# One activation load moved from the SyncE queue to the GpSimd queue in the in-projection of a fused eight-core kernel

## The chip, the cores and the metric

The kernel runs on the 8 cores of one Trainium2 chip. Every core works on its own two sequences of the batch of 16, with the same program and no exchange between cores. The time is the device time in microseconds (us) of the slowest core.

## The reference, cut to what matters

Two layers are computed, each an "attention" part and an FFN part, both with a residual. The change touches the attention part of the second layer, which is a Mamba block:

```python
xn = _layernorm(x, ln_g, ln_b)
xz = xn @ W_in                                   # 1024 -> 4096
xh, z = (xz[..., :D_INNER], xz[..., D_INNER:])   # D_INNER = 2048
xc = jax.nn.silu(_causal_depthwise_conv(xh, conv_w, conv_b))   # 4 taps in time
dbc = xc @ W_x                                   # 2048 -> 96
dt = jax.nn.softplus(dbc[..., :DT_RANK] @ W_dt + b_dt)
y = _selective_scan(dt, Bm, Cm, xc, A) + D * xc  # 16 states
out = (y * jax.nn.silu(z)) @ W_out
```

The other three parts (multi-head attention, a gated FFN with dequantized integer weights, a linear layer with a pooled low-rank term) are not changed.

## The kernel before

The program is built by a small class that records, for each buffer, who wrote and read it last, and puts a semaphore wait in front of an instruction wherever ranges overlap. A range is computed by `fp_of` (L19) as one interval over all partitions of a tensor, so two column slices of one tensor that lie side by side count as overlapping. Each engine runs its instructions in the order in which the program wrote them. `p.dma(..., q="qs")` issues a transfer from SyncE (SP in the profile), `q="qg"` from GpSimd (POOL); a transfer waits at its issuing engine, and what is behind it on that engine waits too. Each queue rotates over 16 semaphores, and a transfer also waits for the one 16 places earlier on its queue (L267, L268).

The four parts run one after the other with a barrier between them. The Mamba part (`block2_body`) runs twice, for batch b = 0 and 1, in these stages: layer norm and transposes into `bfB`; the in-projection with the convolution; the selective scan; the out-projection.

The in-projection is the loop `for ot in range(32)` (L901), one output tile of 128 channels by 2048 times per iteration:

- eight weight tiles of 128x128 are loaded on SP into two slots `wst` (two slices of `fB5`, L856) and cast by VectorE (DVE) into `wsb` (L857, slices of `fB2` and `fB3`, alternating with ot);
- 32 matmuls, four column blocks of 512 with eight terms each, fill the PSUM tiles `pw`;
- for ot < 16 ScalarE (ACT) evicts them into `yq` and POOL issues the store to `xh_s` (L918, 512 KB); for ot >= 16 it evicts into `fB0` and POOL issues two stores to `z_s` (L922, 256 KB each);
- for 4 <= ot <= 19 `psdc_mms(ot - 4)` does four matmuls that read `xcs` and accumulate `dbc` in PSUM;
- for 2 <= ot <= 17 `conv_dt(ot - 2)` follows.

`conv_dt(dt)` (L880) loads channel tile dt of `xh_s` back from DRAM into one of two buffers `xcs` (L882, 512 KB, on SP). POOL zeroes the three columns in front of it (L885; the interval is computed so that this waits for the load). DVE computes four taps (one TENSOR_SCALAR, L200, and three SCALAR_TENSOR_TENSOR, L207), ACT applies silu back into `xcs`, and POOL stores the result to `xc_s` (L892). The buffer `xcs[dt % 2]` was last read by `psdc_mms(dt - 2)`. That is the `psdc_mms(ot - 4)` of the same iteration ot = dt + 2, so from ot = 4 on the load waits for TensorE (PE) to finish it. For ot = 2 and 3 nothing has read the buffer before.

In the profile the instructions of the helpers carry the helper's line: L270 is the issue of any DMA, L94 a wait, L175 a matmul, L187 an ACT instruction, L236 a cast, L261 a memset. `wst` and `wsb` appear there as `fB`.

Of the kernel before, what the change touches and what calls it, by code (L numbers as in the profile page):

```python
# [815 lines left out]
def block2_body(p, C, scr, pf, pb, ins, x_d, xo_d, nbatch=2, P2=None):  # L816
# [3 lines left out]
    xh_s = ins["xh_s"]; xc_s = ins["xc_s"]  # L820
# [40 lines left out]
    for b in range(nbatch):  # L861
# [17 lines left out]

        def conv_dt(dt):  # L880
            xc = xcs[dt % 2]
            p.dma(xc[:, 3:2051], xh_s[b, dt], q="qs")  # L882
            c0 = fA[0] if dt % 2 == 0 else fA[2]
            c1 = fA[1] if dt % 2 == 0 else fA[0]
            p.memset(xc[:, 0:3], 0, eng="g")  # L885
            p.ts(c0[:], xc[:, 3:2051], cw[:, dt * 4 + 3: dt * 4 + 4], MULT,
                 s2=cb[:, dt:dt + 1], op1=ADD)
            p.stt(c1[:], xc[:, 2:2050], cw[:, dt * 4 + 2: dt * 4 + 3], c0[:], MULT, ADD)
            p.stt(c0[:], xc[:, 1:2049], cw[:, dt * 4 + 1: dt * 4 + 2], c1[:], MULT, ADD)
            p.stt(c1[:], xc[:, 0:2048], cw[:, dt * 4 + 0: dt * 4 + 1], c0[:], MULT, ADD)  # L890
            p.act(xc[:, 3:2051], c1[:], AF.Silu)
            p.dma(xc_s[b, dt], xc[:, 3:2051], q="qg")  # L892
# [8 lines left out]
        for ot in range(32):  # L901
            wo = 8 * (ot % 2)
            for dt8 in range(8):
                ws = wst[dt8 % 2]
                p.dma(ws, win_d[dt8 * 128:(dt8 + 1) * 128, ot * 128:(ot + 1) * 128], q="qs")
                p.copy(wsb[wo + dt8], ws, eng="v")
            for tc in range(4):
                ps = pf[tc]
                for dt8 in range(8):
                    p.mm(ps, wsb[wo + dt8], bfB[dt8][:, tc * 512:(tc + 1) * 512],  # L910
                         start=(dt8 == 0), stop=(dt8 == 7), commit=(dt8 == 7))
                if tc % 2 == 1:
                    if ot < 16:
                        xq = yq[ot % 2]
                        p.act(xq[:, (tc - 1) * 512:(tc + 1) * 512],
                              p.pw[tc // 2][:], AF.Identity)
                        if tc == 3:
                            p.dma(xh_s[b, ot], xq[:], q="qg")  # L918
                    else:
                        zt = fB[0][:, 0:1024] if tc == 1 else fB[0][:, 1024:2048]  # L920
                        p.act(zt, p.pw[tc // 2][:], AF.Identity)
                        p.dma(z_s[b, ot - 16, :, (tc - 1) * 512:(tc + 1) * 512], zt, q="qg")  # L922
            if 4 <= ot <= 19:
                psdc_mms(ot - 4)
            if 2 <= ot <= 17:
                conv_dt(ot - 2)
# [15 lines left out]
        for nh in range(2):  # L942
# [38 lines left out]
            for dt in range(16):  # L981
                dtc = dtb[dt % 2]
                xc = xcs[dt % 2]
# [169 lines left out]
```

How the kernel before makes its waits and increments, by code:

```python
    def _wait(self, eng, sname, val):  # L90
        w = self.waited[eng]
        if w.get(sname, 0) >= val:
            return
        self._engine_obj(eng).wait_ge(self.sem[sname], val)
        w[sname] = val
# [40 lines left out]
    def _commit(self, eng, inst, reads, writes, inc=True):  # L136
        self.n_inst += 1
        if eng in ("t",):
            if inc:
                self.cnt["t"] += 1
                inst.then_inc(self.sem["t"], 1)
                val = self.cnt["t"]
                for (kind, nm, lo, hi) in self.pe_pending:
                    self._rec_access(kind, nm, lo, hi, "t", val)
# [6 lines left out]
                    self._rec_access("w", nm, lo, hi, "t", val)  # L151
            else:
                for ap in reads:
                    nm, lo, hi = fp_of(ap)
                    self.pe_pending.append(("r", nm, lo, hi))
                for ap in writes:
                    nm, lo, hi = fp_of(ap)
                    self.pe_pending.append(("w", nm, lo, hi))
        else:
            self.cnt[eng] += 1
            inst.then_inc(self.sem[eng], 1)
            val = self.cnt[eng]
            for ap in reads:
                nm, lo, hi = fp_of(ap)
# [99 lines left out]
    def dma(self, out, in_, q="qs"):  # L264
# [2 lines left out]
        self.qrr[q] = (self.qrr[q] + 1) % self.NSUB  # L267
        self._wait(eng, sub, self.cnt[sub])
        self._dep(eng, [in_], [out])
        inst = self._engine_obj(eng).dma_start(out, in_)
        self.cnt[sub] += 16
        inst.then_inc(self.sem[sub], 16)
        val = self.cnt[sub]
        nm, lo, hi = fp_of(in_)
```

## Time and profile before

| | |
|---|---|
| Time of the kernel before, median of 2 runs | 14349.32 us (14338.98 to 14359.66) |
| Profiled execution, its own time | 14368.07 us |
| Its span, slowest core (core 2) | 14365.5 us |
| Spans of the eight cores | 14291.0 to 14365.5 us |
| Busy on core 2: PE, DVE, ACT, POOL | 6007.7, 5851.1, 3866.1, 685.6 us |

The span is the time from the first to the last instruction of a core. Busy times of the engines overlap, so they do not add up to the span. No engine is busy for half of the span, so the length of each stage is set by chains from engine to engine, and the profile has to be read stage by stage.

### The profile page before, as it was taken

The page shows a single profiled execution, that of the slowest core. Times are in us where ns is not written, and L with a number is a line of the kernel's source. Part 1 is how long each engine was busy: PE and PEld are TensorE (multiplying, and loading weights), DVE is VectorE, ACT ScalarE, POOL GpSimd, SP SyncE. Part 2 cuts the span into 40 slices and gives each one's busy share as a digit, 9 for nine tenths or more (in the row PEclk, how much of TensorE's full clock was granted, in tenths as well). Part 3 has the DMA queues.
Part 4 walks back from the last instruction along what each step waited for, and adds up shares of the span by engine and source line. Part 5 has one row for each costly group of instructions (what it writes and reads, how often), then busy time and mean ns, then how long its engine had stood idle before and what let it go on. Part 6 is the DMA issues. An engine that isn't in the chain of part 4 may idle for free.

```text
span 14365.5 us, 82645 instructions; the slowest of 8 cores (14291.0 to 14365.5 us)
## 1 busy us (share of the span) xinstructions
PE 6007.7 (42%) x20258; PEld 2067.5 (14%) x20544; DVE 5851.1 (41%) x5323; ACT 3866.1 (27%) x5078; POOL 685.6 (5%) x902
## 2 busy tenths in 40 slices
PE   1656654666637748742242222224223222222334
PEld 0211111111113313311110000001011000000111
DVE  1200023100031131122217999982221699999222
ACT  0045530155412122213013332222301233222223
POOL 1000000000000000000001110000000111000000
PEclk9666666666668767765565555556566555555657
DMA  1100011000021121121111010012211100110322
GB/s 28 29 5 0 0 49 52 17 0 0 8 84 46 40 87 41 44 74 58 53 56 52 24 50 32 30 52 91 71 53 54 56 26 29 48 35 26 117 84 81
DMA packets 301282, 640.91 MB, mean 45 GB/s; under 512 B 43281, under 2 KB 158226, under 8 KB 300818
## 3 DMA queue, kind: packets, MB, share of 16 engines
q1 hardware_dynamic: 239282, 425.41, 9.1%
q0 software_dynamic: 61536, 210.21, 3.8%
q8 instruction: 182, 2.98, 0.1%
q14 instruction: 282, 2.31, 0.1%
HBM read 459.05 MB, written 176.42 MB: 44 GB/s over the span
## 4 chain that ended last, share of the span: by engine, by line
PE 29%; issue 21%; DVE 21%; DMA 13%; ACT 13%; DVEq 1%; ACTq 0%; POOL 0%; SPq 0%; POOLq 0%
PE pw L175 17%; PE pnx L175 8%; DVE fB L193 8%; DMA fB<-W_in 6%; ACT eS L187 5%; DVE fB L213 4%; PE pb L180 3%; PE pb L175 2%; DVE ln_bst L246 2%; DMA wst<-w_qkv 2%; DVE fA L207 2%; ACT fA L187 2%; DMA fA<-W_out 1%; ACT at L187 1%; DVE fB L236 1%
## 5 line engine op out<-in xcount | busy, mean ns | idle before, releaser
L175 PE MATMUL pnx<-fB,idn_sb 128*128 128x512 bf16 x1006 | 511.1, 609 | 3176.0 <-DVE fB L193 3176.0
L213 DVE TENSOR_TENSOR_SCAN fB<-fA,fB 128x2048 bf16<-128x2048 bf16 x384 | 1699.1, 4425 | 46.0 <-ACT fA L187 4.6
L187 ACT ACTIVATE eS<-pw,cc_sb 128x1024 bf16<-128x1024 f32 x1024 | 1084.6, 1110 | 1484.0 <-PE pw L175 1484.0
L187 ACT ACTIVATE fA<-fA,A_sb 128x2048 bf16<-128x2048 bf16 x384 | 767.9, 2000 | 2359.9 <-DVE fB L213 2335.3
L175 PE MATMUL pw<-bfB,fB 128*128 128x512 bf16 x2004 | 589.6, 463 | 1253.0 <-DVE fB L236 1249.5
L175 PE MATMUL pw<-qT,kT 64*128 64x512 bf16 x2048 | 770.6, 592 | 668.8 <-ACT eS L187 668.8
L236 DVE CAST avs<-pnx 64x512 bf16<-64x512 f32 x128 | 87.0, 679 | 2005.5 <-PE pnx L175 2005.5
L193 DVE TENSOR_TENSOR fB<-fB,bfC 128x2048 bf16<-128x2048 bf16 x512 | 817.4, 1597 | 135.9 <-PE pb L175 135.9
L175 PE MATMUL pw<-xnT,wqb 128*128 128x512 bf16 x1500 | 540.3, 500 | 275.3 <-DVE wqb L236 270.5
L175 PE MATMUL pnx<-eS,vtok 128*65 128x512 bf16 x2048 | 582.9, 455 | 35.5 <-POOL vtok L261 35.5
L175 PEld LDWEIGHTS pnx<-fB,idn_sb 128*128 128x128 bf16 x1024 | 69.8, 104 | 3618.4 <-issue 3618.4
L213 DVE TENSOR_TENSOR_SCAN fB<-at,fB 128x2048 bf16<-128x2048 bf16 x128 | 566.4, 4425 | 13.9 <-DVE fB L193 0.9
L175 PE MATMUL pb<-fB,idn_sb 128*128 128x512 bf16 x998 | 531.1, 632 | 5.7 <-issue 5.7
L193 DVE TENSOR_TENSOR hb<-sg,pw 128x1024 bf16<-128x1024 bf16 x96 | 117.2, 1221 | 1011.1 <-PE pw L175 980.7
L236 DVE CAST fB<-fB 128x128 bf16<-128x128 f32 x512 | 115.8, 226 | 1003.0 <-DMA fB<-W_in 998.6
L175 PEld LDWEIGHTS pw<-bfB,fB 128*128 128x128 bf16 x2048 | 230.3, 115 | 1611.0 <-issue 1472.9
L175 PE MATMUL pw<-b1xnT,wgT 128*128 128x512 bf16 x1464 | 449.9, 455 | 10.3 <-ACT wuT L187 2.6
L175 PE MATMUL pnx<-hb,wdT 128*128 128x512 bf16 x1504 | 394.5, 424 | 55.3 <-DVE sdT L200 50.6
L175 PE MATMUL pw<-b1xnT,wuT 128*128 128x512 bf16 x1536 | 405.9, 412 | 0.0
L187 ACT ACTIVATE ln_nmu<-ln_agg,cc_sb 128x1 f32<-128x1 f32 x272 | 79.7, 293 | 1188.6 <-DVE ln_agg L251 1188.6
L180 PE MATMUL pb<-idn_sb,wib 128*128 128x128 bf16 x1152 | 247.5, 249 | 315.3 <-DVE wib L236 130.0
L180 PE MATMUL pb<-idn_sb,fB 128*128 128x128 bf16 x512 | 110.6, 250 | 638.4 <-ACT fB L187 504.1
(154 smaller groups left out, 8097.4 us busy)
## 6 DMA issues: line engine op xcount, KB each, us to landing
xt<-x SPq DMA_DIRECT2D x64, 512.0 KB, 3.5
xt<-x1s SPq DMA_DIRECT2D x64, 512.0 KB, 3.2
fA<-x2s SPq DMA_DIRECT2D x64, 512.0 KB, 3.7
fB<-W_in SPq DMA_DIRECT2D x512, 64.0 KB, 1.8
xcs<-xc_s SPq DMA_DIRECT2D x64, 512.0 KB, 3.2
wst<-w_qkv SPq DMA_DIRECT2D x384, 64.0 KB, 1.8
wif<-w_gate SPq DMA_DIRECT2D x48, 512.0 KB, 3.6
wif<-w_up SPq DMA_DIRECT2D x48, 512.0 KB, 4.8
```

The source lines that it names most:

```text
L175: inst = self.nc.tensor.matmul(out, lhsT, rhs, start=start, stop=stop, **kw)
L180: inst = self.nc.tensor.transpose(out_ps, in_sb, ident)
L187: inst = self.nc.scalar.activation(out, in_, func, bias=bias, scale=scale, accum_out=accum_out)
L193: inst = self._engine_obj(eng).tensor_tensor(out, a, b, op)
L207: inst = self._engine_obj(eng).scalar_tensor_tensor(out, in0, scalar, in1, op0, op1)
L213: inst = self.nc.vector.tensor_tensor_scan(out, d0, d1, initial, MULT, ADD)
L236: inst = self._engine_obj(eng).tensor_copy(out, in_)
L246: inst = self.nc.vector.bn_stats(out, in_)
```

## The change

The load of `xh_s` into `xcs` in `conv_dt` is issued from POOL's queue and no longer from SP's. It stands at the same place of the program: on POOL it is behind the store to `xh_s` (or the second store to `z_s`) of the same iteration and ahead of the memset of `xcs`. It is 32 transfers of 512 KB, 16 for each b.

```diff
         def conv_dt(dt):
             xc = xcs[dt % 2]
-            p.dma(xc[:, 3:2051], xh_s[b, dt], q="qs")
+            p.dma(xc[:, 3:2051], xh_s[b, dt], q="qg")
             c0 = fA[0] if dt % 2 == 0 else fA[2]
             c1 = fA[1] if dt % 2 == 0 else fA[0]
             p.memset(xc[:, 0:3], 0, eng="g")
```

## Rows read from the trace of the kernel before

**Rows 1.** The page: the chain that ended last, by engine and line.

```profile
PE 29%; issue 21%; DVE 21%; DMA 13%; ACT 13%; DVEq 1%; ACTq 0%; POOL 0%; SPq 0%; POOLq 0%
```

**Rows 2.** Busy time by stretch: in-projection with, then without convolutions, b = 0.

```profile
core 2: us, PE busy (x) PEld busy (x) DVE busy (x) ACT busy (x) POOL busy (x), PEclk, DMA share, GB/s
...
6632.00:7290.00 658.00, 174.35 (x588) 69.62 (x600) 163.78 (x200) 67.15 (x52) 20.87 (x52) 0.62 0.16 54
...
10270.00:10930.00 660.00, 172.65 (x619) 70.39 (x632) 165.33 (x207) 68.71 (x53) 20.86 (x52) 0.64 0.16 54
```

**Rows 3.** Chain of waits, one iteration, 6775 to 6816 us: start, length, what.

```profile
6785.49 0.45 PE pb L175 x2
6786.02 3.84 DMA xcs<-xh_s
...
6790.15 0.11 POOL xcs L261
...
6798.99 0.23 DVE fB L236
6799.29 1.86 DMA fB<-W_in
```

**Rows 4.** Timeline, 6785 to 6800 us: start, length, engine, instruction [idle before, releaser].

```profile
6786.02 0.33 SPq L270 DMA_DIRECT2D xcs<-xh_s  x1
6786.49 13.12 SPq L270 DMA_DIRECT2D fB<-W_in  x2
6786.77 0.53 POOL L270 DMA_DIRECT2D xh_s<-yq  x1 [24.44 <-ACT yq L187]
6790.15 0.10 POOL L261 MEMSET xcs<- 128x3 bf16 x1 [2.85 <-DMA xcs<-xh_s]
6790.36 1.35 DVE L200 TENSOR_SCALAR fA<-xcs,cw,cbv 128x2048 f32<-128x2048 bf16 x1 [15.29 <-POOL xcs L261]
```

**Rows 5.** Timeline of POOL: iterations ot = 2 (6671 us), 3, and 17.

```profile
6670.98 0.53 POOL L270 DMA_DIRECT2D xh_s<-yq  x1 [19.61 <-ACT yq L187]
6671.51 0.12 POOL L261 MEMSET xcs<- 128x3 bf16 x1
...
7268.93 0.54 POOL L270 DMA_DIRECT2D z_s<-fB  x1 [3.45 <-ACT fB L187]
7271.16 0.10 POOL L261 MEMSET xcs<- 128x3 bf16 x1 [1.70 <-DMA xcs<-xh_s]
```

**Rows 6.** Instructions on `xcs`, whole span: who sat idle until what (us, times).

```profile
  DMA xcs<-xh_s: 77.7, 28
```

**Rows 7.** DMA issues of 6740 to 7220 us: median us to landing.

```profile
xcs<-xh_s SPq DMA_DIRECT2D x12, 512.0 KB, 3.9
xh_s<-yq POOLq DMA_DIRECT2D x12, 512.0 KB, 4.7
fB<-W_in SPq DMA_DIRECT2D x96, 64.0 KB, 1.8
xc_s<-xcs POOLq DMA_DIRECT2D x12, 512.0 KB, 2.9
```

**Rows 8.** DMA issues, whole span, of POOL and SP: median us to landing.

```profile
z_s<-fB POOLq DMA_DIRECT2D x64, 256.0 KB, 2.3
bfC<-bc_s POOLq DMA_DIRECT2D x32, 512.0 KB, 6.8
...
fA<-W_out POOLq DMA_DIRECT2D x32, 512.0 KB, 4.9
```

**Rows 9.** What SP waited for, whole span: us in total, times, longest.

```profile
SPq L94 <- DMA fB<-W_in: 776.3, 482, 4.1
SPq L94 <- DVE fB L236: 544.2, 482, 20.4
...
SPq L94 <- PE pb L175: 340.5, 28, 13.7
```

**Rows 10.** Busy time by stretch, TensorE's part of two iterations: clock 0.82 and 0.65.

```profile
6815.00:6824.00 9.00, 8.38 (x33) 3.82 (x35) 0.00 (x0) 1.06 (x2) 0.00 (x0) 0.82 0.01 2
7014.00:7025.00 11.00, 10.78 (x33) 4.32 (x35) 0.00 (x0) 1.05 (x2) 0.00 (x0) 0.65 0.00 0
```

**Rows 11.** Timeline of POOL: memsets of ot = 4 and 15, b = 0, then b = 1.

```profile
6750.16 0.10 POOL L261 MEMSET xcs<- 128x3 bf16 x1 [4.07 <-DMA xcs<-xh_s]
...
7192.88 0.10 POOL L261 MEMSET xcs<- 128x3 bf16 x1 [2.80 <-DMA xcs<-xh_s]
...
10398.24 0.10 POOL L261 MEMSET xcs<- 128x3 bf16 x1 [2.54 <-DMA xcs<-xh_s]
...
10831.74 0.10 POOL L261 MEMSET xcs<- 128x3 bf16 x1 [2.77 <-DMA xcs<-xh_s]
```

## The prediction

> **What bounds the kernel now.** I read the page first. Its chain that ended last is spread over PE, DVE, DMA, ACT and issue time, none above 29% [rows 1], so no single engine sets the span and a change has to be priced where it stands. The busy time by stretch then gives the size of that place. The part of the in-projection with convolutions takes 658 us for b = 0 and 660 us for b = 1 [rows 2], 9% of the span together. In it PE, DVE and ACT together are busy for 174 + 164 + 67 = 405 of 658 us, even if none of them ever overlapped. The stage is a relay, and what counts is each hand-over.
>
> The chain of waits through one iteration shows the relay [rows 3]. PE ends the `psdc` matmuls at 6785.94; SP issues the load of `xcs` at 6786.02; it lands 3.84 us later, at 6789.86; POOL's memset starts at 6790.15; DVE runs the four taps from 6790.36 on [rows 4]; at 6798.99 DVE makes the first cast of the next weights; then the other seven weight tiles come one by one, and PE begins again. Every piece is on the chain, so a load that lands 1 us later makes the iteration 1 us longer. That is the step on which the whole forecast rests.
>
> Two things sit beside this chain. First, the first weight load of the next iteration is issued by SP right behind the load of `xcs`, at 6786.49 [rows 4]. The median such load lands after 1.8 us [rows 7], and its cast can only come at 6798.99, after the taps. It is hidden with some 10 us to spare. Second, POOL issues the store to `xh_s` at 6786.77, 0.75 us after SP has issued the load [rows 4]. The two transfers are in flight together.
>
> **What the change removes.** SP waits 28 times for PE's `psdc` matmuls, 340.5 us in all [rows 9]. This wait leaves SP. It looks like the gain, but what it held up was the first weight load, which is hidden anyway. With the wait gone that load is issued when its slot is free, during PE's run. The second cannot follow it. The two `wst` slots are side by side in one tensor, so by the interval rule each load waits for the cast of the one before. The 482 waits of SP for a `fB<-W_in` landing and the 482 for a cast [rows 9], of 512 such loads, show that. That cast stands behind the taps on DVE. So exactly one load runs ahead, and it was covered. Price of the removal: 0. If the taps did not cover it, it would be worth 1.8 us an iteration.
>
> **What the change adds.** On POOL the load now stands behind the store to `xh_s`. The issue of a store occupies POOL for 0.53 us [rows 4], so the load is issued at 6787.30, 1.28 us later than SP did it. POOL is in no way late for other reasons: the wait for PE is over by then (6785.94), and so is that for the semaphore of 16 transfers earlier, which is about five iterations back with three transfers each. Behind the load on POOL stand the memset, which waits for it today as well, and the store to `xc_s`, which waits for ACT's silu and has no reader before the scan. Both rotations move by 16 transfers for each b, a full turn, so later stages keep their semaphores.
>
> The delay per load can be written without the issue times. Today POOL finishes issuing the store and then sits idle until the load has landed. After the change it issues the load at that same moment. So the delay is L + 0.29 - w, with L the time from issue to landing of the new load, 0.29 us from landing to memset (6789.86 to 6790.15), and w POOL's idle time now. The sum of w is on record: 77.7 us over 28 loads [rows 6], 2.78 us each. For the four loads of ot = 2 and 3 (two for each b) w is 0, as they were issued long before and had landed: the memset starts right behind the store's issue, at 6671.51 [rows 5]. Added to the time, over 32 loads: the sum of L, plus 32 x 0.29 = 9.3, minus 77.7.
>
> **What is L?** No load of `xcs` from POOL is in the trace. From below: the store to `xc_s`, as large, issued by POOL with little beside it, lands after 2.9 us [rows 7]. From above: the store to `xh_s`, which shares the engines with the load issued 0.75 us before it, lands after 4.7 us [rows 7]. Further up are the POOL loads in crowded stages, 4.9 us for `W_out` and 6.8 us for the broadcasts [rows 8]. The new load will be the second of such a pair, 0.53 us behind the store. The pair as a whole moves as many bytes as before, less the weight tile. I take 4.2 us, between 2.9 and 4.7, nearer to the pair. For the four loads of ot = 16 and 17 the store ahead of it is one of 256 KB, which alone lands after 2.3 us [rows 8]. There I take 3.5 us.
>
> The sum: 28 x 4.2 + 4 x 3.5 + 9.3 - 77.7 = 117.6 + 14.0 + 9.3 - 77.7 = **+63 us**. By kind: 24 ordinary iterations about +1.7 each, four at ot = 16 and 17 about +2 (w is 1.70 us in one of them [rows 5]), and four at ot = 2 and 3 about +4.5, which had been fully hidden.
>
> The Trainium skill, page "DMA: Bandwidth & Descriptors", section "Anatomy of one DMA", fits a transfer from GpSimd as about 2.0 us plus bytes over 436 GB/s. For 512 KB that is 3.2 us, against 2.9 us in [rows 7]. Two in a row would end 4.4 us after the first is issued, so L would be an estimated 3.9 us and the sum 32 x 3.9 + 9.3 - 77.7 = +56 us. The same page puts the first byte of a transfer from GpSimd at about 1 us and of one from SyncE at about 0.6 us; that alone would be 32 x 0.4 = 13 us.
>
> **TensorE's clock.** The granted clock alternates between full (2.4 GHz) and half (1.2 GHz) in this stage, and PE's part of an iteration takes 8.4 or 10.8 us busy with it at 0.82 or 0.65 [rows 10]. Delays shift each run against that alternation. How much this can make is shown by the two b, which do the same work: from the memset of ot = 4 to that of ot = 15 takes (7192.88 - 6750.16)/11 = 40.2 us per iteration for b = 0 and (10831.74 - 10398.24)/11 = 39.4 us for b = 1 [rows 11]. The 0.8 us difference times 28 is about 24 us, of either sign. I take 0 in the sum and 24 us for the range.
>
> **The profiled execution and the median.** The sum is made on an execution of 14368 us (span 14365.5 and 2.6 us around it). It is 19 us above the median of 14349. 14368 + 63 would be 14431 for such an execution; for the median I predict 14349 + 63 = 14412, and say **14412 us**.
>
> **Rivals.**
>
> *The load is as fast as alone (chance 0.22).* L is 2.9 us for all 32: 92.8 + 9.3 - 77.7 = +24 us, 14373. For it: the load loses a competitor, the weight tile. Against: the store's 512 KB are still in flight, and the store itself takes 4.7 us in company.
>
> *The queue serves one transfer after the other (0.20).* The load begins only when the store has landed: L = 2.9 - 0.53 + 2.9 = 5.3 us, and 2.3 - 0.53 + 2.9 = 4.7 us behind a store to `z_s`. Sum: 28 x 5.3 + 4 x 4.7 + 9.3 - 77.7 = +99 us, 14448. For it: both are now in one queue. Against: today's pair overlaps, since 3.9 and 4.7 us with starts 0.75 us apart are less than one after the other; two in one queue are not in these rows.
>
> *SP, once free, brings the weights forward (0.05).* If two loads could run ahead instead of one, the second would leave the chain: 32 x (1.8 us landing + 0.3 us for the first cast and the issue, 6798.99 to 6799.29 [rows 3]) = -67 us, and with +63 about -4 us, 14345. Only the wait of 482 of 512 loads for the cast before [rows 9] speaks against it, but that is a rule of the program and not of timing.
>
> *Slower by over 2% (0.02).* This needs one mechanism: loads issued from POOL land very late, as they do behind a backlog. The point from which it decides is 287 us, that is a sum of L of 287 + 77.7 - 9.3 = 355 us, or 11.1 us a load. The slowest comparable median is 6.8 us [rows 8], with which the sum is 217.6 + 9.3 - 77.7 = +149 us, 14498. There is no backlog in this stage: the DMA engines are busy 16% of it [rows 2]. At 12 us a load it would be +316 us, 14665.
>
> **How the numbers follow.** Forecast (+63 us, L between 3.5 and 4.8): 0.51; the four rivals as above, 0.49 together. With the three middle cases and the clock's 24 us around them, 14349 + 24 - 24 = 14349 is the low end and 14349 + 99 + 24 = 14472, rounded up to 14480 for longer landings, the high end. The range is 14350 to 14480. The likeliest case's own range is 14385 to 14440. A measurement of this kernel can tell about 2% (287 us) from no change, and all cases but one lie within that. Faster by over 2%: 0.01, since no mechanism above reaches it. Within 2%: 0.97. Slower by over 2%: 0.02.
>
> **What would show it.** In the profile of the changed kernel: SP no longer waits for `PE pb`; the first `fB<-W_in` of each iteration is issued during PE's run, and the second still right after the first cast. POOL issues the load 0.53 us after the store to `xh_s`. POOL's idle time before the memset, summed over 32, is the sum of L + 0.29: 141 us forecast, against 77.7 us now. The two in-projection stretches grow from 658 and 660 us by about 31 us each, and all other stages keep their times. I would be wrong if those sums stay near 100 us (the first rival), or near 177 us (the second), if two weight loads ran ahead, or if the stretches change by something other than the memset's wait, such as the clock.

## The result and the profile after

The changed kernel takes 14431.8 us (median of 37 runs) against 14353.9 us (36 runs): a ratio of 1.0050 with a 95% interval of 1.0032 to 1.0068, that is 72 us more (46 to 98). That is within 2%, and small as it is, clear of zero. The forecast was +63 us and 14412 us; its base of 14349 us was 5 us below the median of the 36 runs.

The page of the changed kernel, span and chain, to set beside [rows 1]:

```profile
span 14503.2 us, 82877 instructions; the slowest of 8 cores (14428.0 to 14503.2 us)
...
PE 30%; issue 21%; DVE 21%; DMA 14%; ACT 13%; DVEq 1%; ACTq 0%; POOL 0%; SPq 0%; POOLq 0%
```

The two profiled spans differ by 138 us, about twice what the ratio says. Most of the rest lies where no instruction has changed. The FFN part of the first layer loads its input `x1s` until 6382.0 us on core 2 of the profile before, and until 6449.5 us on core 7 of the one after. A second profile of the same changed kernel (experiment 5) puts that load at 6365.6 us. The granted clock goes with it: from 4250 to 6300 us it is 0.76 before, 0.73 after and 0.79 in the second profile of the changed kernel. No execution with equal clocks was profiled, so that it is the clock alone is argued and not shown. The comparison therefore has to be made inside the stage.

Below are the stretches of core 7 after. The first store to `xh_s` and the last to `xc_s` bound the part of the in-projection with convolutions (columns: duration ns, first to last start in us; b = 0, then b = 1):

```profile
L270 POOL DMA_DIRECT2D xh_s<-yq x16: 531/531/537, 6702.1 to 7283.4; - x16
...
L270 POOL DMA_DIRECT2D xc_s<-xcs x16: 531/531/546, 6755.8 to 7382.4; - x16
...
L270 POOL DMA_DIRECT2D xh_s<-yq x16: 531/531/537, 10386.6 to 10976.3; - x16
...
L270 POOL DMA_DIRECT2D xc_s<-xcs x16: 531/531/537, 10444.6 to 11075.1; - x16
```

On this core that is 680.3 and 688.5 us. I call S the sum of both, averaged over the eight cores. It is 646.0 + 640.6 = 1286.6 us before and 678.7 + 680.9 = 1359.6 us after: **+73 us**, as much as the measured 72. The forecast was +31 us for each b; it was +33 and +40. Each S comes from one profiled execution; a second profile gave 1306.5 us for the kernel before and 1368.8 us for the changed one (experiment 5). So differences of S below some 20 us say little, and M, defined next, is the steadier measure.

One iteration of the changed kernel on the timeline of core 7, to set beside [rows 4]:

```profile
6902.64 0.60 PE L175 MATMUL pb<-xcs,Wx_sb 128*96 128x512 bf16 x2
6904.08 0.53 POOL L270 DMA_DIRECT2D xh_s<-yq  x1 [24.01 <-ACT yq L187]
6904.94 0.53 POOL L270 DMA_DIRECT2D xcs<-xh_s  x1 [0.33 <-issue]
6909.48 0.10 POOL L261 MEMSET xcs<- 128x3 bf16 x1 [4.01 <-DMA xcs<-xh_s]
```

PE ends at 6903.24 and the memset starts 6.24 us later. Before it was 6790.15 - 6785.93 = 4.22 us. I call this interval M. Averaged over the 28 loads from ot = 4 on and over eight cores it was 4.06 us and is now 6.25 us. Between the store's end (6904.61) and the load's issue (6904.94) there are 0.33 us in which POOL does nothing. The forecast had the load follow at once.

The idle times of the instructions on `xcs`, to set beside [rows 6], and landings from 6740 to 7260 us, to set beside [rows 7] (core 7):

```profile
  DMA xcs<-xh_s: 125.5, 32
```

```profile
xh_s<-yq POOLq DMA_DIRECT2D x12, 512.0 KB, 2.9
xcs<-xh_s POOLq DMA_DIRECT2D x12, 512.0 KB, 4.5
```

The store, now first in the queue, lands after 2.9 us, like the store to `xc_s` in [rows 7] with little beside it. The load takes 4.5 us on this core, and 4.1 us in the same stretch on core 2.

Iteration ot = 2, on the timeline of POOL, to set beside [rows 5]:

```profile
6737.40 0.53 POOL L270 DMA_DIRECT2D xh_s<-yq  x1 [17.12 <-ACT yq L187]
6737.96 0.53 POOL L270 DMA_DIRECT2D xcs<-xh_s  x1
6742.92 0.10 POOL L261 MEMSET xcs<- 128x3 bf16 x1 [4.43 <-DMA xcs<-xh_s]
```

The memset stood 0.53 us behind the store's issue and is now 5.52 us behind it. That is the load that had been hidden.

### The profile page after: what moved, and what is told of

Its sections match the earlier page's. It is cut to its first block, busy times and chain, and to the rows that moved or that the text cites. A ratio compares the mean times of both kernels' runs of the same rounds, so it can differ in the third digit from the quotient of the medians.

```text
span 14503.2 us, 82877 instructions; the slowest of 8 cores (14428.0 to 14503.2 us)
## 1 busy us (share of the span) xinstructions
PE 6115.3 (42%) x20544; PEld 2083.1 (14%) x20544; DVE 5852.3 (40%) x5323; ACT 3872.2 (27%) x5078; POOL 703.0 (5%) x934
## 4 chain that ended last, share of the span: by engine, by line
PE 30%; issue 21%; DVE 21%; DMA 14%; ACT 13%; DVEq 1%; ACTq 0%; POOL 0%; SPq 0%; POOLq 0%
PE pw L175 17%; PE pnx L175 8%; DVE fB L193 7%; DMA fB<-W_in 6%; ACT eS L187 5%; DVE fB L213 4%; PE pb L180 3%; DVE ln_bst L246 2%; PE pb L175 2%; DMA wst<-w_qkv 2%; DVE fA L207 2%; ACT fA L187 2%; DMA fA<-W_out 1%; DMA xcs<-xh_s 1%; ACT at L187 1%
## 5 line engine op out<-in xcount | busy, mean ns | idle before, releaser
L175 PE MATMUL pw<-b1xnT,wgT 128*128 128x512 bf16 x1536 | 483.8, 472 | 1.8 <-ACT sg L187 1.8
L175 PE MATMUL pw<-b1xnT,wuT 128*128 128x512 bf16 x1536 | 436.2, 436 | 0.0
```

What stands on the lines that cost most here:

```text
L175: inst = self.nc.tensor.matmul(out, lhsT, rhs, start=start, stop=stop, **kw)
```

## The experiments

The theories at the start: (A) the cost comes from the load's place on POOL behind the store; (B) a load issued by POOL is slower by itself. Every kernel here computes the full reference. The ratios are to the kernel before in runs beside them; M and S are means over the eight cores of one profiled execution. An edit is shown against the changed kernel unless something else is said.

**1. Load ahead of the store, both on POOL.**

```diff
-                            p.dma(xh_s[b, ot], xq[:], q="qg")
+                            late.append((xh_s[b, ot], xq[:]))   # second z_s store likewise
...
             p.dma(xc[:, 3:2051], xh_s[b, dt], q="qg")
+            p.dma(*late.pop(), q="qg")
```

> The changed kernel, load of xcs still issued by POOL, but ahead of the store of xh_s (or the second store of z_s) of the same iteration instead of behind it. Measures: M = from PE's last psdc matmul to POOL's memset (median 4.1 us before, 5.9 after), and S = first store of xh_s to last store of xc_s, both b together, mean of 8 cores (1286.6 us before, 1359.6 after). Theory A (the cost comes from the place behind the store: later issue, and the store's bytes first): M falls to 3.6 to 4.3 us, the loads of ot = 2 and 3 are hidden again, S returns to 1275 to 1300 us and the time to that of before within 0.3%. Theory B (a transfer issued by POOL is itself slower than one issued by SP): M stays above 5 us and S above 1330 us.

Measured: ratio 1.0026 (0.9996 to 1.0057), M 5.05 us, S 1333.7 us. Landings on core 2, 6780 to 7220 us:

```profile
xcs<-xh_s POOLq DMA_DIRECT2D x10, 512.0 KB, 4.4
xh_s<-yq POOLq DMA_DIRECT2D x10, 512.0 KB, 5.1
```

A, as I had put it, falls: with nothing ahead of it the load still costs 1.0 us more in M than in the kernel before. B's marks (M above 5 us, S above 1330 us) are just met. But 1.2 of the 2.2 us are gone, which B alone does not explain. The load takes 4.4 us whether the store is ahead of it or behind it. What the order changed is when it is issued: on average 0.64 us after PE's end and no longer 1.90 us.

**2. The two transfers swapped between the queues.**

```diff
-                            p.dma(xh_s[b, ot], xq[:], q="qg")
+                            p.dma(xh_s[b, ot], xq[:], q="qs")
```

> The changed kernel with the two transfers swapped between the queues: load of xcs on POOL, store of xh_s on SP, which issues it when ACT's eviction ends, ahead of the next weight load. Nothing stands ahead of the load on POOL for ot = 2 to 15. Theory A (place): M (PE's last psdc matmul to memset, 4.1 us before, 5.9 after) is 3.9 to 4.6 us, the load shares the engines with the store as it does in the kernel before; S (1286.6 before, 1359.6 after) is 1275 to 1305 us. Theory B (POOL-issued transfers are slower): M above 5 us, S above 1330 us.

Measured: ratio 1.0069 (1.0026 to 1.0112), M 5.75 us, S 1358.8 us. One iteration and the landings of core 1:

```profile
6764.74 0.33 SPq L270 DMA_DIRECT2D xh_s<-yq  x1
6764.91 0.53 POOL L270 DMA_DIRECT2D xcs<-xh_s  x1 [24.00 <-PE pb L175]
```

```profile
xh_s<-yq SPq DMA_DIRECT2D x10, 512.0 KB, 2.8
...
xcs<-xh_s POOLq DMA_DIRECT2D x10, 512.0 KB, 5.1
```

Issued 0.17 us apart, SP's transfer lands after 2.8 us and POOL's after 5.1 us. SP's was also issued first, and it is a store beside a load, so this run doesn't show which of the three decides. A fairer pair is the load issued 0.7 to 0.8 us ahead of POOL's store, against the load alone (experiment 6), on average over eight cores: from SP 3.65 against 3.41 us, from POOL (experiment 1) 4.31 against 3.64 us. By that, company cost the POOL load 0.7 us and the SP load 0.2 us.

The marks of A are missed and those of B met. But a part of S comes from elsewhere: the store on SP waits for ACT and holds up the weight loads behind it, also in the first iterations, where these loads are not hidden behind taps. So the second store to `xh_s` comes 30.9 us after the first and not 18.7. At ot = 3 the load on POOL also stands behind the store to `xc_s`, which waits for ACT.

**3. Load on SP, held until POOL has issued the store.** Against the kernel before:

```diff
+            p.memset(xc[:, 0:3], 0, eng="g")
             p.dma(xc[:, 3:2051], xh_s[b, dt], q="qs")
...
-            p.memset(xc[:, 0:3], 0, eng="g")
```

> The kernel before, load of xcs on SP, but held there until POOL has issued the store and done the memset, which now stands ahead of the load. DVE waits for the load directly. Theory A (place, not the issuing engine): from PE's last psdc matmul to DVE's first tap, 4.4 us before and 6.1 after, it is 5.5 to 6.5 us, and S (1286.6 us before, 1359.6 after) is 1335 to 1370 us although no load is issued by POOL. Theory B (the issuing engine): the same interval stays under 5 us and S under 1310 us.

Measured: ratio 1.0054 (1.0023 to 1.0084), S 1362.2 us. From PE's end to the first tap 6.04 us, against 4.31 before (M plus 0.25) and 6.51 in the changed kernel. One iteration on core 4:

```profile
6951.99 0.53 POOL L270 DMA_DIRECT2D xh_s<-yq  x1 [23.71 <-ACT yq L187]
6952.51 0.12 POOL L261 MEMSET xcs<- 128x3 bf16 x1
6952.85 0.33 SPq L270 DMA_DIRECT2D xcs<-xh_s  x1
```

The load is SP's again, and still 1.7 of the 2.2 us are there. All marks of A are met. The place is enough to bring most of the cost, even without any load from POOL.

**4. A third buffer, which takes the load off the chain.** Against the kernel before:

```diff
-    xcs = [... for i in range(2)]
+    xcs = [... for i in range(3)]
...
+        for xc in xcs:
+            p.memset(xc[:, 0:3], 0, eng="g")
...
-            xc = xcs[dt % 2]
+            xc = xcs[dt % 3]          # in conv_dt and psdc_mms
-            p.memset(xc[:, 0:3], 0, eng="g")
```

> The kernel before, load of xcs on SP, with a third xcs buffer in the convolution (the load no longer waits for the psdc matmuls of its own iteration) and the memset of the three leading columns done once per b ahead of the loop. If the load was on the chain only because of the buffer, SP issues it behind the last weight load of the iteration, it lands after about 3.5 us while PE runs, DVE's taps (8.6 us) run beside PE's 8 to 11 us, and an iteration with a convolution shrinks from 40 us to about 3.5 + 8.7 + 0.3 + 7 x 2.2 = 28 us. That is 12 us x 28 = 330 us less, near 14020 us, ratio 0.977, and S falls from 1286.6 to about 940 us. The rival: the taps are held by something else (the buffers fA, ACT, the store of xh_s), and the gain is under 100 us.

Measured: 13988.3 us, ratio 0.9742 (0.9699 to 0.9785), S 922.6 us. One iteration on core 4:

```profile
6904.77 0.33 SPq L270 DMA_DIRECT2D xcs<-xh_s  x1
...
6906.67 9.33 PE L175 MATMUL pw<-bfB,fB 128*128 128x512 bf16 x32 [16.97 <-DVE fB L236]
6908.95 1.35 DVE L200 TENSOR_SCALAR fA<-xcs,cw,cbv 128x2048 f32<-128x2048 bf16 x1 [2.53 <-DMA xcs<-xh_s]
```

Load and taps run beside PE, and the next load of this kind is issued at 6932.63, 27.9 us later, where an iteration took 40. It was the lack of a free buffer that had kept the load on the chain.

**5. The changed kernel again, and the kernel before again,** to have their rows on the chips of the later experiments.

> The changed kernel itself, beside the next three on one chip, as their reference. M, from the end of PE's last psdc matmul to POOL's memset, was 4.06 us on average before and 6.25 after (28 loads, 8 cores); S, first store of xh_s to last store of xc_s, both b, mean of 8 cores, was 1286.6 and 1359.6 us. Both theories expect M of 6.0 to 6.5 us, S within 15 us of 1359.6, and a ratio to the kernel before of 1.003 to 1.007.

> The kernel before itself, for its rows on the same chip as the runs beside it. M 3.9 to 4.2 us, S 1275 to 1300 us.

Measured: changed kernel 1.0019 (0.9999 to 1.0038), M 6.34 us, S 1368.8 us; kernel before M 4.18 us, S 1306.5 us. The difference in S is 62 us (against 73), in M 2.16 us (against 2.19); the two profiles are of different chips. The S of the kernel before is above the 1300 us that I had written, and the ratio of the changed kernel is below my 1.003. Its interval reaches down to no change, so this set of runs alone would not show the slowdown; the 37 and 36 runs of the result do.

**6. The load alone, from POOL and from SP.** The store waits behind the memset, so it starts when the load has landed. Against experiment 1; the version from SP also has `q="qs"` in the load:

```diff
-            p.dma(*late.pop(), q="qg")
...
             p.memset(xc[:, 0:3], 0, eng="g")
+            p.dma(*late.pop(), q="qg")
```

> Changed kernel, load of xcs on POOL, with the store of xh_s (or the second of z_s) issued by POOL only after the memset, that is when the load has landed. The load has the DMA engines to itself. Theory A (a POOL-issued load is as fast as an SP-issued one once it has no company): issue to landing 2.9 to 3.4 us, M about 4.0. Theory B (a POOL-issued load takes 1 to 1.6 us longer by itself, as 5.0 against 3.4 us at ot = 2 and 3 suggests): issue to landing 4.2 to 5.0 us, M 4.8 to 5.6.

> The same with the load of xcs on SP, store on POOL after the memset. Both theories expect 3.2 to 3.6 us from issue to landing and M of 3.4 to 3.9 us, against 4.06 in the kernel before; beside the run with the load on POOL the difference is that of the issuing engine alone: under 0.5 us by A, 1.0 to 1.6 us by B. The loads of ot = 2 and 3 no longer stand behind ACT's eviction, so their taps run beside PE: some 8 to 10 us less for each of four. S about 1286.6 - 28 x 0.5 - 4 x 9 = 1237 us.

Measured: POOL 0.9974 (0.9946 to 1.0001), M 4.39 us, S 1267.0 us; SP 0.9969 (0.9944 to 0.9994), M 3.80 us, S 1255.2 us, 18 us above what I had written. Landings on core 0, b = 0, first of the kernel with the load on POOL, then of the one with it on SP:

```profile
xcs<-xh_s POOLq DMA_DIRECT2D x14, 512.0 KB, 3.6
```

```profile
xcs<-xh_s SPq DMA_DIRECT2D x15, 512.0 KB, 3.4
```

The issuing engine alone makes 0.2 us in the landing and 0.6 us in M. Where the rest comes from shows in one iteration of each (core 4), POOL's first:

```profile
6829.87 0.60 PE L175 MATMUL pb<-xcs,Wx_sb 128*96 128x512 bf16 x2
6831.02 0.53 POOL L270 DMA_DIRECT2D xcs<-xh_s  x1 [23.25 <-PE pb L175]
```

```profile
6832.92 0.60 PE L175 MATMUL pb<-xcs,Wx_sb 128*96 128x512 bf16 x2
6833.60 0.33 SPq L270 DMA_DIRECT2D xcs<-xh_s  x1
```

POOL answers PE's end after 0.55 us, SP after 0.08 us. That and the landing make 0.7 us. Some 0.2 us come back behind the landing, where three waits of POOL for DVE stand ahead of the memset when the load is SP's and ahead of the load when it is POOL's (4 and 1 waits behind the landing; 0.29 and 0.11 us from landing to memset).

B's 1 to 1.6 us fall for the load alone, and A's "under 0.5 us" is missed by 0.1. The 5.0 us that had suggested B, at ot = 2 and 3 of experiment 1, were loads with weight loads from SP beside them. Here such loads take 5.2 us again from POOL and 3.4 us from SP. That suggests that a POOL load suffers most from transfers of SP, but no run separates this from the different order of issue.

The version with the load on POOL and the store after it is 102 us of S better than the changed kernel (1368.8), with the same queue for the same load. Some 61 of them come up to the taps of ot = 4, since the loads of ot = 2 and 3 no longer wait for ACT; the others go with an M that is 1.95 us shorter.

**7. The one change, made to the kernel with the third buffer.** Against experiment 4:

```diff
-            p.dma(xc[:, 3:2051], xh_s[b, dt], q="qs")
+            p.dma(xc[:, 3:2051], xh_s[b, dt], q="qg")
```

> The kernel with the third xcs buffer and the memset ahead of the loop (its S was 922.6 us, its ratio to the kernel before 0.974), with the one change under study: load of xcs on POOL. By the reading that the load's place behind the store decides, the third buffer is worth nothing here: the store waits for ACT's last eviction, the load is issued behind it, and an iteration takes as long as in the changed kernel less the wait for psdc and the memset (0.3 + 0.3 us): S 1335 to 1360 us, ratio to before 1.001 to 1.006. The change then costs about 430 us and not 73. The rival: the load is late but DVE's taps still overlap PE in part, and S stays under 1150 us.

Measured: ratio 1.0036 (1.0019 to 1.0053), S 1374.8 us. S is 452 us above experiment 4 (profiled on another chip), of the size expected, and 15 us above the upper end of the range I gave. The third buffer is worth nothing once the load stands behind a store that waits for ACT. The same kernel helps to see where the 0.33 us come from. With three buffers, the loads up to ot = 4 take a buffer that nothing has read in this b. POOL at ot = 4, then at ot = 5, where the buffer has been used (core 2):

```profile
6828.84 0.53 POOL L270 DMA_DIRECT2D xh_s<-yq  x1 [24.21 <-ACT yq L187]
6829.46 0.54 POOL L270 DMA_DIRECT2D xcs<-xh_s  x1
...
6871.85 0.53 POOL L270 DMA_DIRECT2D xh_s<-yq  x1 [25.45 <-ACT yq L187]
6872.71 0.54 POOL L270 DMA_DIRECT2D xcs<-xh_s  x1 [0.33 <-issue]
```

The gap is 0.09 us at ot = 4 and 0.33 us at ot = 5, although everything waited for has long been done. It is not the wait for PE alone. The trace has every wait as a record of its own (L94): three stand between store and load at ot = 4, seven at ot = 5, and one of the seven is for PE. The changed kernel has them on its chain of waits (core 7):

```profile
6904.14 0.04 issue
6904.19 0.02 POOLq L94
6904.20 0.04 issue
6904.24 0.02 POOLq L94
...
6904.44 0.49 issue
6904.94 4.43 DMA xcs<-xh_s
```

The waits follow one another every 0.06 us, and the load is issued some 0.5 us after the last. (In experiment 7 the third and the seventh stand at the end of these 0.5 us, so they add nothing.) In the changed kernel, on all eight cores, one wait at ot = 2 and 3 leaves a gap of 0.03 us, five leave mostly 0.27 us, and six, at ot = 4 to 6, leave 0.33 us. Three of them are for DVE, one for PE, one for the store to `xc_s`, and the sixth for the transfer 16 places earlier.

**8. Why SP's lost wait bought nothing: the two weight slots apart.** The changed kernel with

```diff
-    wst = [fB[5]...[:, 0:128], fB[5]...[:, 128:256]]
+    wst = [fB[5]...[:, 0:128], fB[4]...[:, 0:128]]
```

> The changed kernel, with the two weight slots wst in two different tensors (fB5 and fB4), so that they no longer count as overlapping and two weight loads can run ahead of the casts. This tests why the wait that the change took from SP bought nothing. By the prediction's reading exactly one load ran ahead because of the shared interval: now two do, the loads go in pairs, and the stretch from the first cast to PE shrinks from 16.5 us to about 7.5 to 9 us, with or without a convolution: S (about 1360 us in the changed kernel) falls by some 32 x 8 = 260 us to about 1100 us, the kernel to a ratio of about 0.970 to before. The rival (the loads are held by the queue or by the landing time and not by the slots): S stays above 1300 us.

Measured: 13949.6 us, ratio 0.9693 (0.9651 to 0.9735), S 1111.7 us. From the first cast to PE 9.2 us instead of 16.7 (a little above the 7.5 to 9 expected), while M stays at 6.38 us. One iteration on core 7:

```profile
6712.98 0.55 DVE L236 CAST fB<-fB 128x128 bf16<-128x128 f32 x2
...
6713.28 9.12 SPq L270 DMA_DIRECT2D fB<-W_in  x8
...
6722.24 9.02 PE L175 MATMUL pw<-bfB,fB 128*128 128x512 bf16 x32 [24.62 <-DVE fB L236]
```

Two casts stand together behind the taps: two loads ran ahead. It was the slots' shared interval, and neither the queue nor the landing.

**9. Both gains.** The kernel before with the edits of experiments 4 and 8.

> The kernel before, load of xcs on SP, with a third xcs buffer, the memset ahead of the loop, and the two weight slots in different tensors. If the two gains are independent, an iteration with a convolution takes 3.5 + 8.7 + 8.5 = about 20 us, S about 690 us, and the rest of the in-projection (28 iterations) is near PE's own 11 to 14 us instead of 18 to 20. Ratio to before about 0.942 to 0.952.

Measured: 13486.5 us, ratio 0.9370 (0.9322 to 0.9417), S 651.2 us. It beats both kernels, by 6.3% the one before. That is more than the 4.8 to 5.8% expected.

## Why the prediction was right, and where it was not

**The chain.** The step on which all rested, that a later landing makes the iteration longer by as much, holds. Over eight cores M grew by 2.19 us x 28 = 61 us. The four loads of ot = 2 and 3 added about 4.7 us each, 19 us. The stretches from the first cast to PE and from PE's start to the end of `psdc` changed by -1 and -3 us. That makes 76 us, against 73 of S. Of the rest, 2.4 us is the pause told below: S ends with the last store to `xc_s`, which it held up before and not after.

**The sum of L: right by two errors that cancel.** POOL's idle time is 125.5 us and the 32 issues of the loads add 32 x 0.53 = 17.0 us: 142.5 us from issue to memset, where the text had 141. But its parts were not as taken. The landings sum to 139.0 us on this core, 4.3 us a load, where the text had 131.6 (4.2, and 3.5 at ot = 16 and 17, where it was 3.7). And from landing to memset it was 0.11 us and not 0.29: before, three waits for DVE stood behind the landing, and now they stand ahead of the load (experiment 7). That makes 3.5 us and not 9.3. The one term was 7 us too low and the other 6 us too high, and that they cancel is luck.

Two things beside it were not right. The text wrote that POOL's *idle time* would come to 141 us. It left out that the load's own 0.53 us of issue is not idle; read as written, that mark was missed. And the lower bound of 2.9 us came from a store. A load from POOL with nothing large beside it takes 3.6 us (experiment 6), so the rival "as fast as alone" would have been priced at 32 x 3.6 + 9.3 - 77.7 = +47 us, not +24.

**The mis-sized term: the moment of issue.** The text had the load issued at the store's end, 1.28 us later than SP did it, with the wait for PE "over by then" and so at no cost. The waits were over and still cost POOL 0.27 to 0.33 us in each of the 28 iterations from ot = 4 on (experiment 7), some 8 us in all. With them the sum is 142.5 + 8 - 77.7 = +73 us. That this is the figure of S is no proof: it sets core 7 after against core 2 before, and leaves out the pause.

**A pause that moved.** POOL pauses for 2.4 us without a releaser in the profile, on the same instruction of its stream on all eight cores. Before, it fell ahead of the last store to `xc_s` for b = 0 (7285.13 on core 2) and of a store to `z_s` for b = 1, for which nobody in this stage waits. After, it fell ahead of the store to `xh_s` at ot = 13 for b = 0 and ahead of the load at ot = 14 for b = 1, both on the chain, 4.8 us in all. No term of the forecast had it. The first of them on core 7:

```profile
7200.34 0.53 POOL L270 DMA_DIRECT2D xh_s<-yq  x1 [27.89 <-issue]
7201.16 0.53 POOL L270 DMA_DIRECT2D xcs<-xh_s  x1 [0.28 <-issue]
```

ACT had ended at 7197.41. The second profile of the changed kernel has both pauses at the same places. So it seems to belong to a place in the instruction stream, and the change moved the program against it; what it is, no run here shows.

**The wait taken from SP** was priced at 0, and the after profile has no wait of SP for `PE pb`. The second weight load still stands behind the first cast:

```profile
6916.65 1.94 issue
6918.88 1.76 DMA fB<-W_in
```

The first line ends at the cast of 6918.59, and the load is issued behind it. Experiment 8 shows the reason given to be the true one. The rival with weights brought forward is excluded for this change, and its price was too low: with pairs the gain was 7.5 us an iteration rather than 2.1, since every load of the eight profits.

**The rivals.** "As fast as alone" (+24 us) is out, since L was 4.3 us and the same load alone took 3.6. "One transfer after the other" (+99 us) needed L = 5.3 us. The overlap on the engines is real, but the order in the queue hardly matters for L (4.4 us ahead of the store, 4.1 to 4.5 us behind it). "Slower by over 2%" needed 11.1 us a load. For the clock 24 us had been allowed; PE's part of the iterations, where it would show, changed by -3 us. It differed more in another stage (0.76 and 0.73), where the two profiled spans drew apart.

**Beside the fit.** The estimate from the Trainium skill, page "DMA: Bandwidth & Descriptors", section "Anatomy of one DMA", gave L = 3.9 us for the second of a pair and +56 us. The trace gave 4.3 us. The Trainium skill's 0.4 us (same page) between the first bytes of the two paths ("Specifications": about 1 and 0.6 us) stands beside 0.2 us in the landing and 0.5 us in the answer to PE, measured in experiment 6.

## What to carry to other kernels

Before moving a transfer to another queue, write down what stands ahead of it there and what that waits for. Here the queue itself cost 0.6 us a load without company and 1.0 us beside a store, and the place behind a store that waits for another engine most of the rest. Together it was 2.2 us where the load was on the chain already, 4.7 us where it had been hidden, and about 14 us an iteration (452 us over 32) in a kernel that could have prefetched it. Count the waits in front of the transfer too: on POOL each took 0.06 us here even when it was long met. And before counting a removed wait as a gain, look for the next wait of the same queue: here it was a false overlap of two buffer slots, worth 3% of the kernel when taken away.

## What had not been expected of the hardware

In experiment 6 the store is issued while DVE's first tap runs, and its issue takes twice as long (core 4, load on POOL, then load on SP):

```profile
6835.09 1.35 DVE L200 TENSOR_SCALAR fA<-xcs,cw,cbv 128x2048 f32<-128x2048 bf16 x1 [14.10 <-POOL xcs L261]
6835.38 1.18 POOL L270 DMA_DIRECT2D xh_s<-yq  x1 [0.47 <-POOL xcs L261]
```

```profile
6837.55 1.35 DVE L200 TENSOR_SCALAR fA<-xcs,cw,cbv 128x2048 f32<-128x2048 bf16 x1 [13.54 <-POOL xcs L261]
6837.90 1.11 POOL L270 DMA_DIRECT2D xh_s<-yq  x1 [0.53 <-issue]
```

Both issues end 0.12 and 0.11 us after DVE's instruction (6836.44 and 6838.90), instead of after 0.53 us. The Trainium skill, page "SBUF — State Buffer", section "Who interferes with whom", says that a `tensor_scalar` in a two-port mode holds the port pair which GpSimd needs to write descriptors, so that the later of the two waits until the other has finished. By that, the trace agrees. For the change itself it played no part: DVE is idle when the load is issued. Whether it would matter for a load issued by POOL beside DVE's taps, no run here shows.
